# Bias added on the chip with plain scatters, three more gated products turned by DMA, int8 weight turned a step earlier

**Profiler page.** How to read it: one execution, slowest core, us unless ns; L and a number is a source line. 1 busy time by engine, 2 the same in 40 slices (tenths; PEclk the granted TensorE clock), 3 DMA queues, 4 the chain that set the end, 5 groups by cost and what they waited for, 6 DMA issues and landing times.

```text
span 158.2 us, 2979 instructions
## 1 busy us (share of the span) xinstructions
PE 145.2 (92%) x796; PEld 77.0 (49%) x796; DVE 121.7 (77%) x262; ACT 101.9 (64%) x205; POOL 111.5 (70%) x139
## 2 busy tenths in 40 slices
PE   6898799999998999999999999999999999999900
PEld 2486485755354554444444444444444444476400
DVE  4849899895757929788898898888768768799920
ACT  6937899599935896978868767653654544534300
POOL 7055866778769433379999999958659589888640
PEclk9968999999999999999999999999999999999985
DMA  4997868764991894428796887786664764715040
GB/s 159 350 311 205 302 165 297 202 203 125 322 354 43 307 243 125 87 66 113 134 156 86 149 117 123 132 125 124 82 88 80 99 81 77 112 10 123 4 175 24
DMA packets 32303, 24.05 MB, mean 152 GB/s; under 512 B 24736, under 2 KB 24736, under 8 KB 32288
## 3 DMA queue, kind: packets, MB, share of 16 engines
q1 hardware_dynamic: 28816, 15.47, 37.5%
q0 software_dynamic: 3328, 8.39, 27.3%
q10 hardware_dynamic: 144, 0.01, 0.1%
HBM read 9.71 MB, written 8.39 MB: 114 GB/s over the span
## 4 chain that ended last, share of the span: by engine, by line
PE 69%; DVE 10%; ACT 6%; issue 5%; POOL 3%; DMA 2%; DVEq 1%; ACTq 0%; POOLq 0%
PE ps_ya L732 9%; PE ps_h L707 9%; PE ps_ya L737 9%; PE ps_h L709 9%; PE ps_h L708 9%; PE ps_ya L733 9%; PE ps_ya L779 7%; DMA xg<-in_x_dram,row_of 2%; PE ps_q L766 2%; PE ps_x L626 2%; POOL out_dram L394 2%; DVE ffn_max L1166 1%; ACT unread L480 1%; PE ps_u L654 1%; PE ps_h L674 1%
## 5 line engine op out<-in xcount | busy, mean ns | idle before, releaser
L707 PE MATMUL ps_h<-wt,x_t 128*128 (+1 forms) x76 | 28.8, 379 | 0.7 <-DVE x_t L994 0.7
L708 PE MATMUL ps_h<-wt,x_t 128*128 (+1 forms) x76 | 28.8, 379 | 0.0
L709 PE MATMUL ps_h<-wt,x_t 128*128 (+1 forms) x76 | 28.8, 379 | 0.0
L732 PE MATMUL ps_ya<-wt,a_t 128*128 (+1 forms) x72 | 27.3, 379 | 1.1 <-DVE a_t L1137 1.1
L733 PE MATMUL ps_ya<-wt,a_t 128*128 (+1 forms) x72 | 27.3, 379 | 0.0
L390 POOL DMA_INDIRECT out_dram<-ctx_sb,row_of x12 | 22.0, 1830 | 2.3 <-issue 2.3
L329 POOL DMA_INDIRECT xg<-in_x_dram,row_of x16 | 16.0, 1002 | 9.5 <-DVE row_of L937 5.7
L1081 DVE SCALAR_TENSOR_TENSOR xg<-ps_ya,y_coef,xg 128x512 f32 (+1 forms) x18 | 13.5, 750 | 11.7 <-PE ps_ya L737 9.9
L528 ACT ACTIVATE ctx_sb<-xg,mv 128x512 f32<-128x512 f32 x16 | 11.5, 721 | 11.4 <-DVE mv L1097 9.6
L737 PE MATMUL ps_ya<-wt,a_t 128*128 (+1 forms) x72 | 18.7, 379 | 0.0
L377 POOL TENSOR_TENSOR rs<-ve,half 128x1 f32<-128x1 f32 x16 | 8.9, 558 | 12.7 <-ACT ve L532 12.7
(11 more groups left out here) (179 smaller groups left out, 308.0 us busy)
## 6 DMA issues: line engine op xcount, KB each, us to landing
out_dram<-bias_row SPq DMA_DIRECT2D x4, 1024.0 KB, 5.5
ctx_sb<-in_ctx_dram SPq DMA_DIRECT2D x3, 1024.0 KB, 7.9
ctx_sb<-in_ctx_dram SPq DMA_DIRECT2D x2, 512.0 KB, 3.9
ffn_sb<-in_L_ffn_weight_dram SPq DMA_DIRECT2D x1, 1024.0 KB, 5.8
a_t<-a_nat SPq DMA_TRANSPOSE x24, 3.8
xg<-in_x_dram,row_of POOLq DMA_INDIRECT x16, 3.8
bias_in<-in_L_ffn_bias_dram SPq DMA_DIRECT2D x1, 256.0 KB, 7.9
out_dram<-ctx_sb,row_of POOLq DMA_INDIRECT x16, 5.5
```

The lines of the kernel that those rows point to most:

```text
L707: pe.matmul(to, x_hi, hi, start=(k == 0), stop=False)
L708: pe.matmul(to, x_lo, hi, start=False, stop=False)
L709: mm = pe.matmul(to, x_hi, lo, start=False, stop=(k == K - 1))
L732: pe.matmul(ps_y, a_hi, w_at(e0, 0, k, 0, D), start=(k == 0), stop=False)
```

**Starting point.**

- median of 3 runs: 161.99 us (159.78 to 162.42)
- profiled execution, its own time: 160.27 us
- its span in the profile: 158.2 us
- TensorE matmul busy: 145.2 us (92%)
- VectorE busy: 121.7 us (77%)
- GpSimd busy: 111.5 us (70%)
- ScalarE busy: 101.9 us (64%)
- chain that ended last: TensorE 69%, VectorE 10%, ScalarE 6%, issue 5%, GpSimd 3%
- DMA: 24.05 MB; HBM written 8.39 MB

**Task.**

```python
# B, S, D = 4, 512, 512; E = 4; experts' three weights are all ctx[e]
expert_ids = jnp.minimum(clip(token_ids, 0, 24999) // 6250, 3)
y_e = (silu(h @ ctx[e].T) * (h @ ctx[e].T)) @ ctx[e].T      # h = layernorm(x)
x = x + tanh(g_xattn) * y_(expert of the token)
# int8: per-row scale of the weight, per-token scale of h2 = layernorm(x)
acc = round(h2 / x_scale) @ round(weight / w_scale).T
x = x + tanh(g_ffn) * (acc * x_scale * w_scale + bias)
```

**Modification.** All sixteen tiles get their bias on the chip (GpSimd's `biased`, now at the end of a step) and are scattered plainly; the fill of the output is gone. Pairs 3, 4 and 5 are turned by DMA too. The int8 weight is turned at step 4, and its conversion by ScalarE stands ahead of `silu(5)`. VectorE's load of the tile number moves ahead of the reduction of the int8 weight.

```diff
--- before.py
+++ after.py
@@ -181,7 +181,6 @@
         ctx_in = [sem(f"ctx_in{n}") for n in range(E + 1)]
         gathered = [sem(f"gathered{t}") for t in range(T)]
         scattered = [sem(f"scattered{b}") for b in range(4)]
-        biased_out = sem("biased_out")
         x_turned = [sem(f"x_turned{b}") for b in range(4)]
         a_turned = [[sem(f"a_turned{b}_{part}") for part in range(2)] for b in range(4)]
         consts = sem("consts")
@@ -218,8 +217,6 @@
 
         BY_DVE, BY_DVE_LAST = 4, T - 4
 
-        BIAS_STEPS = range(3, 7)
-
         BY_DMA = 6
 
         def normed_at(s):
@@ -230,7 +227,7 @@
             return wt[:, bass.ds(e0 + (part * K + j) * D + f, n)]
 
 
-        A_DMA = range(6, 18)
+        A_DMA = range(3, 18)
 
         def pe_before(j):
             return j - len([i for i in A_DMA if i < j])
@@ -275,13 +272,6 @@
             sp.dma_start(bias_in[:, :], ffn_bias.rearrange("(a d) -> a d", a=1).to_broadcast([P, D]))\
               .then_inc(ffn_in, 16)
             for s in range(J):
-                if s == BIAS_STEPS[0]:
-                    sp.wait_ge(bias_ready, 1)
-                if s in BIAS_STEPS:
-                    n = s - BIAS_STEPS[0]
-                    parts = T // len(BIAS_STEPS)
-                    sp.dma_start(out_rows.rearrange("(t p) d -> p t d", p=P)[:, n * parts:(n + 1) * parts, :],
-                                 bias_row[:, :].unsqueeze(1).to_broadcast([P, parts, D])).then_inc(biased_out, 16)
                 for t in normed_at(s - 1):
                     if t >= BY_DMA:
                         sp.wait_ge(R["xln"], t - BY_DMA + 1)
@@ -363,7 +353,13 @@
 
             def biased(i):
                 gp.wait_ge(R["x1"], i + E + (i == L))
-                after(gp, o_dve, i - 2 - BY_DVE_LAST)
+                if i == 0:
+                    gp.wait_ge(bias_ready, 1)
+
+                if i - 3 < BY_DVE_LAST:
+                    after(gp, R["o"], i - 2)
+                else:
+                    gp.wait_ge(o_dve, i - 2 - BY_DVE_LAST)
                 gp.tensor_tensor(x1b[i % 3], xg[:, i, :], bias_row[:, :], ALU.add).then_inc(R["x1b"], 1)
 
             def rounded(i):
@@ -379,20 +375,17 @@
             def summed(i):
                 gp.wait_ge(R["yt"], i + 1)
                 after(gp, scattered[i % 4], 16 * (i // 4))
-                gp.tensor_tensor(o_[i % 4], yt[i % 2], xg[:, i, :], ALU.add).then_inc(R["o"], 1)
+                gp.wait_ge(R["x1b"], i + 1)
+                gp.tensor_tensor(o_[i % 4], yt[i % 2], x1b[i % 3], ALU.add).then_inc(R["o"], 1)
 
             def scatter(i):
                 rows = bass.IndirectOffsetOnAxis(ap=row_of[:, i:i + 1], axis=0)
-                if i == 0:
-                    gp.wait_ge(biased_out, 16 * len(BIAS_STEPS))
                 if i < BY_DVE_LAST:
                     gp.wait_ge(R["o"], i + 1)
-                    gp.indirect_dma_start(out_rows, rows, o_[i % 4], None, bounds_check=N - 1,
-                                          compute_op=ALU.add).then_inc(scattered[i % 4], 16)
                 else:
                     gp.wait_ge(o_dve, i - BY_DVE_LAST + 1)
-                    gp.indirect_dma_start(out_rows, rows, o_[i % 4], None, bounds_check=N - 1,
-                                          oob_is_err=False).then_inc(scattered[i % 4], 16)
+                gp.indirect_dma_start(out_rows, rows, o_[i % 4], None, bounds_check=N - 1,
+                                      oob_is_err=False).then_inc(scattered[i % 4], 16)
 
             def ffn_scaled():
                 for c in range(K):
@@ -405,8 +398,6 @@
                                      ALU.mult, ALU.add).then_inc(ffn_rounded, 1)
 
             for s in range(J):
-                if BY_DVE_LAST <= s - 5 < T:
-                    biased(s - 5)
                 if s == 0:
                     x_rstd(3)
                     x_norm(3)
@@ -424,6 +415,8 @@
                     rounded(s - 5)
                 if 0 <= s - 7:
                     scatter(s - 7)
+                if 0 <= s - 5 < T:
+                    biased(s - 5)
                 if s == 3:
                     ffn_scaled()
             scatter(L - 3)
@@ -573,13 +566,14 @@
                     x_sum(5)
                 if 0 <= s - 5 < T:
                     x1_centre(s - 5)
+                if s == 5:
+                    ffn_ints(0)
+                    ffn_ints(1)
                 if s < J:
                     silu(s)
                 if s in A_DMA:
                     a_high(s)
                 if s == 5:
-                    ffn_ints(0)
-                    ffn_ints(1)
                     act.wait_ge(ffn_turned, 3)
                     act.wait_ge(gate_neg, 1)
                     act.activation(step_row[:, :], ps_acc, ACT.Copy, scale=gates[:, 4:5]).then_inc(step_ready, 1)
@@ -836,13 +830,13 @@
                     e.append(load_expert(s + 1))
                 if 0 <= s - 6 < T:
                     int8_product(s - 6)
-                if s == 5:
-                    ffn_weight_turned()
                 if 0 < s < J - 1:
                     second_product(s - 1, e[s - 1])
                 if s == 1:
                     norm(3)
                     unit(6)
+                if s == 4:
+                    ffn_weight_turned()
                 if s == J - 1:
 
                     second_product(s - 1, e[s - 1], range(0, K // 2))
@@ -1157,7 +1151,7 @@
 
             def summed(i):
                 dve.wait_ge(R["yt"], i + 1 + (i == L))
-                dve.wait_ge(R["x1b"], i - BY_DVE_LAST + 1)
+                dve.wait_ge(R["x1b"], i + 1)
                 dve.wait_ge(scattered[i % 4], 16 * (i // 4))
                 dve.tensor_tensor(o_[i % 4], yt[i % 2], x1b[i % 3], ALU.add).then_inc(o_dve, 1)
 
@@ -1207,14 +1201,14 @@
                     unit_low(7)
                 if s == 0:
                     masks()
+                if 0 < s:
+                    tile[s - 1] = load_tile(s - 1)
                 if s == 3:
                     ffn_steps()
                 if 0 <= s - 6 < T:
                     second_scaled(s - 6)
                 if s in A_DMA:
                     a_low(s)
-                if 0 < s:
-                    tile[s - 1] = load_tile(s - 1)
 
             summed(L - 3)
             a_low(J - 1)
```

**Forecast.** The prediction took TensorE to bound the kernel from 48 us on, at 6.27 us a step. Its terms, 1.2 + 0.3 + 0.4 = +1.9 us on 161.99, gave 163.9 us, range 161.0 to 166.8.

**After the run.** New time over old: 1.0326, so slower.

| | before | changed |
|---|---|---|
| median of 5 runs each | 161.36 us (159.78 to 162.42) | 166.37 us (165.74 to 166.53) |
| span of the profiled execution | 158.2 us | 164.7 us |
| GpSimd busy | 111.5 us (70%) | 124.6 us (76%) |
| VectorE busy | 121.7 us (77%) | 129.4 us (79%) |

The ratio is 1.0326, with a 95% interval of 1.0283 to 1.037: the changed kernel is 5.0 us slower.

The account below looks back on a forecast made before the run.

Parts of the forecast that it names:

- the price of a GpSimd step: GpSimd's step from 70 to 102 us: plain scatter gives back about 1.0 us, bias addition costs 1.30, net +0.2 to +0.3.
- The term of +0.4 us for six steps: GpSimd's full stretch, 70 to 102 us: net +0.2 to +0.3 us a step, less 0.7 us, taken as +0.4 us.
- less 0.7 us: Deducted from GpSimd's added time: the 0.7 us between the rounding's end (83.10 us) and its turn (83.78).
- the 0.33 that the prediction gave back for an earlier start: GpSimd's next instruction starts 1.04 us after a plain scatter instead of 1.37 after an accumulating one.
- strongest way to slower: The two GpSimd instructions behind a scatter stay slow: 0.97 us more a step, 5.1 us in place of 0.4, 168.6 us.
- The front: Up to the first rounded tile's turn: saved TensorE turns lost waiting for GpSimd, +1.2 us, plus 0.3 for pair 5.
- +1.2 us for the wait on its rounding: TensorE waits for the int8 weight's rounding before pair 3's second product; first rounded tile turned at 59.8 us, not 58.65.
- VectorE's load of the tile number, counted at 1.26 us: Stands ahead of the reduction that the weight's rounding needs, so the rounding ends near 50.25 us instead of 48.99.
- 1.2 + 0.3: Loss before GpSimd's full stretch: 1.2 us for the wait on the weight's rounding, 0.3 for pair 5's late gated product.
- The 0.3 us: Pair 5's gated product comes late, made by VectorE after pair 3's residual, with 3.8 us for its DMA turn: +0.3 us.
- Its removal gives nothing: The 4 MB fill of the output was not waited for, so dropping it saves no time.

**Why the prediction was wrong.**

The prediction was 163.9 us (161.0 to 166.8), within 2% of before; 166.37 us against 161.36 is a loss of 5.0 us, ratio 1.0326 (1.0283 to 1.037). The time lies in the range, but the loss was over twice the 1.9 us forecast, and past the 2% that the prediction thought it would most likely stay within.

**The main cause.** GpSimd was given a bias addition in steps where it had no time left, and the addition pushed its neighbours into VectorE's two subtractions of the step. These make the float16 low part of x (L991) and of the gated product (L1127), each from two inputs in SBUF; where one of them meets a GpSimd instruction, one of the two waits. A step of GpSimd in that stretch went from 6.26 to 7.31 us. TensorE, which needs 6.27 us for a step, waited for the rounded tile, and fell 5.4 us behind within six steps. With the addition left out the kernel took 161.03 us (ratio to before 1.0006); with the addition kept and only the first input of these subtractions moved to PSUM (for tiles and pairs from 6 on) it took 160.14 us (ratio 0.9937), with a step of GpSimd of 6.38 us. Without its waits the addition all but fits, at 0.11 us a step over TensorE's 6.27; the 0.93 us a step that come on top are what costs. They are two waits, of 0.49 and 0.44 us: the 128x1 root of x takes 1.04 us instead of 0.55, the rounding 1.13 instead of 0.69. With the subtraction of x alone moved to PSUM, the first fell away and the second stayed: step 6.84 us, ratio 1.0108.

**The step that failed: the price of a GpSimd step.** The prediction counted the addition at 1.30 us, gave back 1.0 us for the plain scatter, and so made a step 0.2 to 0.3 us longer. The step became 1.05 us longer. What it left out is that an instruction's time depends on what VectorE runs beside it. It let the root and the norm fall to the times that they have alone (0.55 and 0.77 us). The norm did fall, from 1.16 to 0.77; the root did not, and the rounding, which it had taken as fixed, rose. The term of +0.4 us for six steps was +5.4. (Its own figures, 0.2 to 0.3 us in each of six steps less 0.7 us, add up to 0.5 to 1.1 us and not to 0.4; that is small beside the rest.)

The changed kernel's step without these waits, 6.38 us, is only 0.12 above the step before, but that is no proof that the addition costs so little, as the step before had waits of this kind too. With the same two subtractions reading PSUM in the kernel before, GpSimd idled 0.40 to 0.55 us in those steps (6.17 to 6.27 us) in which TensorE waited for nothing. Its own work there was 5.72 us in a step with 0.55 us of idle time, and against that the changed step is 0.66 us longer: 1.23 us for the addition, about half of it given back by the root, which is short again behind the addition (0.57 us against 1.07 behind the accumulating scatter).

The hint was in the rows of before. The norm took 1.16 us at 85.84 us and 0.77 alone, and VectorE's subtraction of x ran from 85.70 to 86.36 us:

```profile
85.70 0.66 DVE L997 TENSOR_TENSOR x_nat<-xn,x_nat 128x512 f16<-128x512 f32 x1
```

The prediction put the excess down to the scatter ahead of it. With the subtraction reading PSUM in the kernel before, the accumulating scatter was still there and the norm took 0.77 us: it was the subtraction. The next instruction then started 1.13 us after that scatter, where it had been 1.36, so 0.23 us of the 0.33 that the prediction gave back for an earlier start were no cost of the scatter either. The root's 1.09 us stayed in that run, so there the scatter ahead is the likelier cause, as the prediction had it.

The Trainium skill states this in "SBUF — State Buffer", section "Who interferes with whom": a VectorE instruction with two SBUF inputs contends with a GpSimd instruction that reads SBUF, and one with at most one SBUF input, outside the two-port modes, does not. The runs agree: subtraction of x 1.38 us on average with both inputs in SBUF, 0.66 us with one in PSUM.

**Its strongest way to slower** came true in size, by luck: it said 0.97 us more in each GpSimd step and 168.6 us, if the two instructions behind the scatter stay slow. The step gained 1.05 us. Of the two the root stayed slow and the norm did not, with the rounding in its place, and not because of the scatter.

**The front: read wrongly, size about right by luck.** The prediction took the int8 weight to be turned ahead of the second product of pair 3, and counted +1.2 us for the wait on its rounding. In the diff the turn stands behind that product, at the end of the step. The changed kernel starts that product at once and waits 0.92 us at the weight's turn; the first rounded tile is turned at 57.93 us and not at the 59.8 forecast. VectorE's load of the tile number, counted at 1.26 us, took 0.22 us in the chain of the changed kernel. The rounding was late all the same (it ended at 50.88 us, 50.25 were forecast), as GpSimd's four roundings took 3.59 us instead of 2.68 and its four scalings 1.97 instead of 1.41. With the subtractions of x and of pairs 6 and up from PSUM, the four roundings took 0.68 us each again (mean 682 ns) and TensorE no longer waited for them, so the excess of the roundings was such a meeting too. The four scalings still took 1.96 us there.

What the front saved up to there it lost one step on: the first int8 product waited 0.84 us for ScalarE's conversion. In step 5 ScalarE now has the weight's conversion (1.91 us) ahead of its silu and the gated product behind it, and comes to the conversion `q` at 61.03 us instead of 59.84. The front alone, put into the kernel before, took 162.04 us, ratio 1.0071: +1.1 us, where the prediction had 1.2 + 0.3. The 0.3 us were for a late gated product of pair 5; in the changed kernel TensorE didn't wait for it.

**The fill.** "Its removal gives nothing" is doubtful, and no run removes the fill alone. With the bias part alone, and so without the fill, the first rounded tile was turned 0.84 us earlier, as the wait of 0.75 us ahead of the second product of pair 3 was gone. Ahead of that wait VectorE loads a tile number, and its idle time there was 1.76 us before and 0.65 us in that run. The wait is not a fixed one, though. It was 0.75 us in the profile of before and 0.29 in the one of before with the subtractions from PSUM, both with the fill.

**What stays open.** Front and bias measured alone give 1.0071 x 1.0201 = 1.027; together they are 1.033. No run tests where that last half per cent comes from. Waits of 0.2 to 1.5 us for a DMA turn of the gated product come in four of the eight profiles, at different places (135.88 us with the front alone, 144.92 us, of 0.53 us, in the changed kernel, 97.39 us in the kernel before with the subtractions from PSUM) and have no cause here. What they add to the medians was not measured.

**What to carry to other kernels.**

An engine that is full but not on the critical path has no room: sum its step from start to start, compare it with the bottleneck's step, and price an addition by the time that is left (here 0.01 us by the rows, as 6.26 of 6.27 us were taken), not by its share of busy time over the span. That time can itself be partly waiting: here some 0.5 us of the full step were. Where GpSimd and VectorE both work out of SBUF, look for instructions whose time varies from row to row: a 128x1 instruction at 1.04 us in one place and 0.55 in another has waited, and the one beside it with two SBUF inputs is the first suspect. Before moving work to GpSimd, lay VectorE's two-input instructions beside the new order; reading one of the two inputs from PSUM removed the waits here without taking a single instruction from either engine. The runs show the time only: PSUM held other values there, and what it costs to have the right ones in PSUM at that moment was not measured.

**What the runs showed of the hardware.**

- An instruction that waits because a VectorE instruction with two inputs in SBUF and a GpSimd instruction meet is shown as busy, not idle. In the changed kernel GpSimd's and VectorE's rows are full of nines, and part of that is waiting: VectorE's busy time was 129.4 us, and 119.9 us with the two subtractions reading PSUM, with the same instructions.
- The start of a row doesn't tell who goes first. The subtraction of x began 0.14 us ahead of the bias addition (87.17 and 87.31 us), and yet the addition took its usual 1.27 us and the subtraction 1.98. The Trainium skill, in "SBUF — State Buffer", section "SBUF: two separate sides", says that whichever starts first gets the shared ports for the whole instruction. By the starts that the rows show, this was the other way round here. In the kernel before, the same subtraction also began 0.14 us ahead of a GpSimd instruction, the norm (85.70 and 85.84), and there it took 0.66 us and the norm waited. So two pairs of rows with the same distance ended in opposite ways; which of the two took the ports first, the rows can't show.
- In a row of GpSimd instructions without a gap, a waiting VectorE instruction gets in between two of them. So the addition delays the subtraction, and the subtraction then delays the tiny root behind the addition by 0.49 us, nearly as long as a whole subtraction (0.66 us).
- A plain indirect scatter of one tile took GpSimd 1.08 us and let the next instruction start 1.12 us after it; the accumulating one took 1.84 us, with the next one 1.36 us after it. Part of that was VectorE's: with the two subtractions reading PSUM the accumulating one took 1.60 us, with the next one 1.13 us after it. With the bias addition left out, plain scatters took 1.09 to 1.42 us, with the next one up to 1.46 us after.
